# Second layer of a two-layer mixture kernel: engine orders that run across groups

## What was changed

All eight groups now run through one loop body per engine, in which `prev` is the tail of the group before, `this` the group itself and `more`/`ahead` the next ones; a ninth body holds the last tail. `main` is parted into `base` and `first_slot`, which other products may come between. The adapter inputs are split first and then masked: VectorE multiplies the high and the low halves of up and gate together by the spread mask, read from PSUM, in place of a copy, four masks and four splits. The tail takes the product of `down_A` with the mix of both slots in place of the product with the second slot, and the second mask becomes the difference that goes with it; so only the first slot's values are split. The gathered rows are multiplied by their shares on ScalarE and added by VectorE, in halves of a group in place of quarters. The copy of the router's logits moves from VectorE to ScalarE. The number of matmuls stays.

```diff
 # VectorE
-    def mask_u(g, q, a, b):
-        ...
-            V.tensor_tensor(um[:, n % 2, :], ua[:, n // 2, :], mk[:, q, n % 2, :], ALU.mult).then_inc(um_done, 1)
+    def split_ua(g, j):
+        dve.wait_ge(ua_hi, 2 * g + j + 1)
+        V.tensor_tensor(ual[:, j, :], pf[:, j, :], uah[:, j, :], ALU.subtract).then_inc(ua_lo, 1)
+    def mask_u(g, i):
+        dve.wait_ge(bc_done, spread_at(g, i))
+        dve.wait_ge(ua_lo, 2 * g + 2)
+        reach(dve, (base_done, delta_done)[i], g * C1)
+        chosen = pf[:, SPREAD_BANK[i], :].unsqueeze(1).broadcast_to([P, 2, G])
+        V.tensor_tensor(uh[:, i, :, :], uah[:, :, :], chosen, ALU.mult).then_inc(u_done, 1)
+        V.tensor_tensor(ul[:, i, :, :], ual[:, :, :], chosen, ALU.mult).then_inc(u_done, 1)
...
+    def body(t, q, prev, this, more, ahead):        # conditions left out
+        hidden(u, 5, 0); route_part(t, CUT1, ROUTE1)
+        weigh(u, 5, 0, p); weigh(u, 4, 1, p); split_ua(t, 1)
+        hidden(u, 5, 1); mix(u, 4); weigh(u, 5, 1, p)
+        mask_u(t, 0); mix(u, 5); mask_u(t, 1)
+        mask_t(u, 0, p); combine(g, 1); mask_t(u, 1, p)
+        hidden(t, 0, 0); join_t(u); weigh(t, 0, 0, q); hidden(t, 1, 0); split_t(u)
+        weigh(t, 1, 0, q); hidden(t, 0, 1); weigh(t, 0, 1, q); add(u)
+        hidden(t, 1, 1); mix(t, 0); weigh(t, 1, 1, q); mix(t, 1); split_x(g)
+        hidden(t, 2, 0); mask_adapters(g); weigh(t, 2, 0, q); split_adapters(g); combine(t + 2, 0)
+        hidden(t, 2, 1); hidden(t, 3, 0); weigh(t, 2, 1, q); weigh(t, 3, 0, q); mix(t, 2)
+        split_y(g, p); hidden(t, 3, 1); weigh(t, 3, 1, q); mix(t, 3)
+        route_part(g, 0, 1); hidden(t, 4, 0); route_part(g, 1, 1 + SUB); split_ua(g, 0)
+        route_part(g, 1 + SUB, EXP1); weigh(t, 4, 0, q); route_part(g, EXP1, MASKS1)
+        hidden(t, 4, 1); route_part(g, MASKS1, CUT1)
 # TensorE
-    main(t, 5, q); turn(g); delta(t, 4); spread(g, 0); accumulate(t, 3); spread(g, 1)
-    delta(t, 5); spread(g, 2); down(t, last, 0); spread(g, 3); accumulate(t, 4); spread(g, 4); down(t, last, 1)
+    def body(t, q, prev, this, more, ahead):        # conditions left out
+        base(t, 0, q); delta(u, 5); turn(t); down_a(u, 3, 1); down_a(u, 4, 0)
+        spread(t, 1); spread(t, 0); down_a(u, 5, 0); base(t, 1, q); down_a(u, 4, 1)
+        spread(t, 2); first_slot(t, 0); spread(t, 4); first_slot(t, 1); down_a(u, 5, 1); spread(t, 3)
+        down(u, 0, 0, this)
+        for c in range(1, C1):
+            down(u, 0, c, this); down(u, 1, c - 1, this)
+        delta(t, 0); down(u, 1, C1 - 1, this); delta(t, 1); down_b(u)
+        base(t, 2, q); turn_x(g); base(t, 3, q); first_slot(t, 2); adapters(g); down_a(t, 0, 0)
+        delta(t, 2); first_slot(t, 3); project(g); delta(t, 3); base(t, 4, q); router(g, 1 - q)
+        first_slot(t, 4); turn_logits(g); lora_a(g, 1 - q, 0); lora_a(g, 1 - q, 1)
+        down_a(t, 1, 0); delta(t, 4); down_a(t, 0, 1); base(t, 5, q); down_a(t, 2, 0)
+        first_slot(t, 5); down_a(t, 3, 0); down_a(t, 1, 1); down_a(t, 2, 1)
...
+    def down_a(t, c, i):
+        pe.wait_ge((c_lo, mix_lo)[i], chunk(t, c))
...
+        part = (ch[r(c), c % 2, :], cl[r(c), c % 2, :]) if i == 0 else (mh[r(c), c, :], ml[r(c), c, :])
+        mm3(pe, pa[:, i, :], w(W1_BLK + c * BLK1 + 2 * D + 2 * P, P, c), part, ...)
 # ScalarE
+    def scale(g, h):
+        for n in range(2):
+            reach_then(act, y_in[n], 16 * (4 * g + 2 * h + 2), act_passed)
+        for b in range(2):
+            for k in range(2):
...
+                last = nc.scalar.activation(yg[:, b, k, :], yg[:, b, k, :], ACT.Copy, scale=share)
+        last.then_inc(scaled, 1)
...
+    split_c(t, 0); silu(t, 0, 1); split_c(t, 1); scale(t + 2, 0); silu(t, 1, 1)
...
 # GpSimd
-                        sub(cl[r(c), c % 2, i, :], s[r(c), c % 2, i, :], ch[r(c), c % 2, i, :], c_lo)
+                    sub(cl[r(c), c % 2, :], s[r(c), c % 2, 0, :], ch[r(c), c % 2, :], c_lo)
```

More of the change, by code:

```diff
@@ L1098, in _ @@
                 over_turns(pool, body)
-EVENTS = [(0, 0)] + [e for c in range(1, C1) for e in ((c, 0), (c - 1, 1))] + [(C1 - 1, 1)]
-NE = len(EVENTS)
-AT = {e: n for n, e in enumerate(EVENTS)}
+GATHER_HALVES = 2
 def phase_3(nc, A, big, signals):
@@ L1243, in _ @@
                 sp.dma_start(sel[:, :], A["sel_1"]).then_inc(idx_in, 16)
[L1244 to L1253, removed]
+                store_x1(0)
+                load(1)
+                over_groups_ahead(sp, body)
                 sp.wait_ge(x1_stored, 16 * NG)
@@ L1292, in prepare_c, with turn_logits @@
                     last.then_inc(lt_done, 1)
-                    for k in range(KD):
-                        last = mm3(pe, pf[:, 0, :], w(W1_UA + k * P), (yh[:, q, k, :], yl[:, q, k, :]), k == 0, k == KD - 1)
-                    last.then_inc(ua_done, 1)
+                def turn_logits(g):
                     reach_then(pe, lt_copied, g + 1, pe_passed)
@@ L1312, in turn, with spread, base @@
                     last.then_inc(turned_done, 1)
-                def spread(g, n):
+                def spread(g, i):
                     pe.wait_ge(turned_copied, g + 1)
[L1317 to L1322, removed]
-                              start=True, stop=True).then_inc(bc_done, 1)
[L1325 to L1329, removed]
+                    if i == 0 and isinstance(g, int) and g == 0:
+                        pe.wait_ge(idx_in, 32)
+                    if i == 1:
+                        pe.wait_ge(ua_lo, 2 * g + 2)
+                    if i == 2:
+                        pe.wait_ge(u_done, 4 * g + 2)
+                    if i == 3:
+                        pe.wait_ge(spread_copied, copied_at(g, 1))
+                    if i == 4:
+                        pe.wait_ge(spread_copied, copied_at(g, 2))
+                    pe.matmul(pf[:, SPREAD_BANK[i], :], sel[:, i * P:(i + 1) * P], cT[:, :],
+                              start=True, stop=True).then_inc(bc_done, 1)
+                def base(t, c, q):
+                    reach(pe, m1_done, chunk(t, c - 2))
                     o = W1_BLK + c * BLK1
@@ L1333, in main, with lora_b, first_slot @@
                             mm3(pe, pair[c % 2][j][:, :], w(o + (j * KD + k) * P), (yh[:, q, k, :], yl[:, q, k, :]), k == 0, False)
+                def lora_b(c, i, done):
+                    o = W1_BLK + c * BLK1
+                    for j in range(2):
+                        last = mm3(pe, pair[c % 2][0 if c == C1 - 1 else j][:, :], w(o + 2 * D + j * P),
+                                   (uh[:, i, j, :], ul[:, i, j, :]), False, True)
+                    last.then_inc(done, 1)
+                def first_slot(t, c):
@@ L1334, in main @@
                     if c == 0:
[L1335 to L1338, removed]
+                        pe.wait_ge(u_done, 4 * t + 2)
+                    lora_b(c, 0, base_done)
                 def delta(t, c):
-                    pe.wait_ge(m_done, event(t, c, 0))
@@ L1343, in delta @@
[L1343 to L1350, removed]
+                    pe.wait_ge(m0_done, chunk(t, c))
+                    if c == 0:
+                        pe.wait_ge(u_done, 4 * t + 4)
@@ L1351, in accumulate @@
+                    lora_b(c, 1, delta_done)
+                def down_a(t, c, i):
+                    pe.wait_ge((c_lo, mix_lo)[i], chunk(t, c))
                     if c == 0:
                         reach(pe, t_masked, 2 * t)
[L1353 to L1376, removed]
-                        block(0, 1)
-                        return
-                    for c in range(2, C1 - 1):
-                        block(0, c)
-                    accumulate(t, C1 - 1)
-                    if not last_group:
-                        pe.wait_ge(bc_copied, N_SEL1 * (t + 2))
-                    for c in range(C1 - 1):
-                        block(1, c)
-                    for o in range(KD):
-                        last = block(o, C1 - 1)
-                    last.then_inc(down_done, 1)
@@ new lines, in down_a, with out, tokens, down @@
+                    part = (ch[r(c), c % 2, :], cl[r(c), c % 2, :]) if i == 0 else (mh[r(c), c, :], ml[r(c), c, :])
+                    mm3(pe, pa[:, i, :], w(W1_BLK + c * BLK1 + 2 * D + 2 * P, P, c), part,
+                        c == 0, c == C1 - 1).then_inc((a0_done, a1_done)[i], 1)
+                def out(b):
+                    return pf[:, b // 2, (b % 2) * D:(b % 2 + 1) * D]
+                def tokens(a, b):
+                    return a[:, b * P:(b + 1) * P]
+                def down(t, o, c, more):
+                    pe.wait_ge(mix_lo, chunk(t, c))
+                    if c == 0 and more:
+                        pe.wait_ge(spread_copied, copied_at(t + 1, (4, 3)[o]))
+                    for b in (2 * o, 2 * o + 1):
+                        last = mm3(pe, out(b), (tokens(mh[r(c), c, :], b), tokens(ml[r(c), c, :], b)),
+                                   w(W1_BLK + c * BLK1 + 2 * D + 3 * P, D, c), c == 0 and b % 2 == 0, False)
+                    if o == 1:
```

(276 more changed lines are left out.)

392 lines of the change are left out of this document (143 added, 249 removed).

## The program it belongs to

```python
gate_logits = jnp.einsum('bsd,ed->bse', x, gate_w)
topw, sel = jax.lax.top_k(gate_logits, TOP_K)                  # TOP_K = 2
topw = jax.nn.softmax(topw.astype(jnp.float32), axis=1)        # over the sequence
base_up = xt @ w_up.T                                          # 256 -> 704
base_gate = xt @ w_gate.T
for e in range(NUM_EXPERTS):
    c = jnp.sum(jnp.where(sf == e, wf, 0.0), axis=1)
    lo_up = LORA_ALPHA * (xt @ up_A[e].T @ up_B[e].T)          # rank 16
    lo_gate = LORA_ALPHA * (xt @ gate_A[e].T @ gate_B[e].T)
    h_e = jax.nn.silu(base_up + lo_up) * (base_gate + lo_gate)
    ch = c[:, None] * h_e
    mixed_h = mixed_h + ch
    lora_down = lora_down + LORA_ALPHA * (ch @ down_A[e].T @ down_B[e].T)
out = mixed_h @ w_down.T + lora_down
```

## Baseline

| | |
|---|---|
| median of three runs | 1373.67 us (1371.03 to 1375.52) |
| profiled execution, its span | 1373.0 us |
| TensorE busy | 1221.2 us (89%) |
| VectorE busy | 789.2 us (57%) |
| GpSimd busy | 538.3 us (39%) |
| ScalarE busy | 468.5 us (34%) |

### Profiler output for the unedited kernel

One profiled execution on the slowest core, in us unless ns is written; L12 is line 12 of the kernel. 1 busy time (PEld: TensorE's weight loads), 2 busy tenths in 40 slices (PEclk: granted clock), 3 DMA queues, 4 the chain that ended last, 5 costly groups with the idle time before them and its releaser, 6 DMA issues. The chain is left out here.

```text
span 1373.0 us, 19807 instructions
## 1 busy us (share of the span) xinstructions
PE 1221.2 (89%) x5842; PEld 968.6 (71%) x5843; DVE 789.2 (57%) x1565; ACT 468.5 (34%) x887; POOL 538.3 (39%) x526
## 2 busy tenths in 40 slices
PE   6999999999999938999993699989798988989897
PEld 5787877878787726878872467767576766767676
DVE  4345345353543655555552577686767677785854
ACT  3332322323223213333330343443434343443522
POOL 0222223232222307556523254554535354552534
PEclk9999999999999958999995799989999999999999
DMA  5000000100000014444433101102010201101000
GB/s 191 24 20 28 24 24 23 43 28 23 23 28 24 5 28 118 128 117 120 118 78 98 62 24 39 54 8 77 16 62 23 69 23 38 54 8 46 0 31 16
DMA packets 52148, 67.44 MB, mean 49 GB/s; under 512 B 5819, under 2 KB 44497, under 8 KB 52049
## 3 DMA queue, kind: packets, MB, share of 16 engines
q1 hardware_dynamic: 45569, 49.00, 11.2%
q0 software_dynamic: 6528, 17.83, 4.7%
HBM read 44.79 MB, written 22.02 MB: 49 GB/s over the span
## 5 line engine op out<-in xcount | busy, mean ns | idle before, releaser
L1720 POOL TENSOR_TENSOR p_cl<-p_s,p_ch 128x512 fp32r<-128x512 f32 x96 | 142.1, 1496 | 247.6 <-ACT p_ch L1506 247.3
L826 POOL TENSOR_TENSOR p_hl<-p_s,p_hh 128x512 fp32r<-128x512 f32 x64 | 84.0, 1313 | 350.9 <-ACT p_hh L584 350.9
L675 DVE TENSOR_TENSOR p_s<-p_s,p_pair 128x512 f32<-128x512 f32 x64 | 43.9, 687 | 151.3 <-ACT p_s L579 150.2
L579 ACT ACTIVATE p_s<-p_pair 128x512 f32<-128x512 f32 x64 | 38.3, 598 | 233.7 <-PE p_pair L108 233.7
L1638 DVE TENSOR_TENSOR p_s<-p_s,p_pair 128x512 f32<-128x512 f32 x96 | 65.8, 685 | 79.8 <-ACT p_s L1501 78.2
L1501 ACT ACTIVATE p_s<-p_pair 128x512 f32<-128x512 f32 x96 | 56.5, 597 | 160.3 <-PE p_pair L108 160.2
L106 PE MATMUL p_pair<-w_xl,w_wh 128*128 128x512 f32 x256 | 102.2, 399 | 0.0
L107 PE MATMUL p_pair<-w_xh,w_wl 128*128 128x512 f32 x256 | 101.3, 396 | 0.0
L108 PE MATMUL p_pair<-w_xh,w_wh 128*128 128x512 f32 x256 | 101.1, 395 | 0.0
L106 PE MATMUL p_pair<-p_yl,w_wh 128*128 128x512 f32 x176 | 74.8, 425 | 26.7 <-DVE p_s L1638 26.2
L1740 POOL DMA_INDIRECT w_xraw<-y,p_places x64 | 67.7, 1058 | 57.9 <-DVE p_xc L1586 39.8
(11 more groups left out here) (317 smaller groups left out, 3407.3 us busy)
## 6 DMA issues: line engine op xcount, KB each, us to landing
y<-p_yb SPq DMA_DIRECT2D x72, 128.0 KB, 1.8
p_stage<-w SPq DMA_DIRECT2D x36, 121.5 KB, 2.5
w_xraw<-xT SPq DMA_DIRECT2D x8, 512.0 KB, 3.7
h<-p_rows SPq DMA_DIRECT2D x8, 512.0 KB, 3.2
p_xc<-x SPq DMA_DIRECT2D x8, 512.0 KB, 4.4
x<-p_xc SPq DMA_DIRECT2D x8, 512.0 KB, 3.0
p_yo<-x SPq DMA_DIRECT2D x8, 512.0 KB, 3.9
out<-p_yo SPq DMA_DIRECT2D x8, 512.0 KB, 3.0
```

Source lines behind the costliest of these rows:

```text
L826: nc.gpsimd.tensor_tensor(hl[:, c % RING, :], s[:, c % 2, :], hh[:, c % RING, :], ALU.subtract).then_inc(h_lo, 1)
L1720: nc.gpsimd.tensor_tensor(out, a, b, ALU.subtract).then_inc(sem, 1)
```

## Forecast, written ahead of the run

TensorE was taken to bound the kernel: 62.5 us of work plus 6.5 us of waits and slow clock make 69 us a group against 75; 6 us times seven groups, 42 us, off 1373.7 gives about 1332 us, range 1310 to 1356.

## Timing with the edit

The edit saved 4.7% of the run time.

The changed kernel took 1309.5 us (1307.6 to 1309.9) against 1374.6 us in the same session: a ratio of 0.953, 95% interval 0.951 to 0.955, 65 us saved.

The account below looks back on a forecast made before the run.

Parts of the forecast that it names:

- That TensorE bounds the layer, and that only its waits and slow clock could be saved: Second layer: TensorE busy 67 to 70 of a group's 75 to 77 us; matmuls unchanged, 12.5 us lost per group.
- That new matmuls would fill the hand-over between two groups: Next group's first base products and last group's down projection surround the routing's end and the spreads, filling TensorE's gaps.
- That 6.5 us of waits and slow clock would stay in each group, because VectorE still runs the routing and the masks in line: Per group: routing still precedes freeing a PSUM pair, adapters' mask the first adapter product; 6.5 us left, 69 against 75.
- The work itself: TensorE's work per group: 49.5 us of 512-column matmuls, 10 of 256-column ones, transposes about 3; 62.5 us in 75.
- the remainder: The 6.5 us of waits and slow clock left in each group, giving 69 us against 75.
- GpSimd's relief only as fewer splits: GpSimd loses half its splits of weighted hidden values and all of the adapter masks' splits; no separate size given.
- That the start loses about 4 us, that the earlier base products repay it, and that the end stays: Start, gathers in halves scaled on ScalarE: may lose about 4 us, repaid by earlier first base products; end unchanged.

## Review

### Why the prediction came out too high

The forecast was 1332 us, from 69 us a group in place of 75; measured were 1309.5 us.

*That TensorE bounds the layer, and that only its waits and slow clock could be saved:* right. In six groups in the middle of the layer the same 1915 matmuls took 458.5 us before and 386.8 us after. Of the 71.7 us, 45.9 were idle time, all of it gone, and 25.8 the same work busy longer, most of it by a mean granted clock of 0.95 that became 1.00.

*That new matmuls would fill the hand-over between two groups:* right. With the first two base products alone put back ahead of their adapter products the kernel took 1347.3 us, 38 us more than the changed kernel, and TensorE's idle time in the six groups was 15.9 us in place of none.

*That 6.5 us of waits and slow clock would stay in each group, because VectorE still runs the routing and the masks in line:* this is the step that failed. None stayed. In the six groups TensorE had no wait, at 64.5 us a group: 12 us a group were saved, where 6 were forecast. The work itself was estimated nearly right (62.5 us, 2 us low); the remainder was a guess with no row behind it. The group before was set low too: 75 us, the shorter of two groups, and 76.4 over six. The forecast counted GpSimd's relief only as fewer splits, and did not ask what else GpSimd's time held up. In the old orders, with the second slot's splits and the waits for them left out, the kernel took 1327.3 us, 46 us less; with as many GpSimd subtractions put back into results that nothing waits for, 1364.7 us. VectorE's mask, with both inputs in SBUF, took 1.91 us before, 1.23 us without the splits and 1.80 us with the subtractions put back, and its routing 8.9, 6.5 and 8.9 us a group. So VectorE's line that was to hold TensorE was slow in good part because of GpSimd, and the change shortens it: the routing takes 6.5 us a group, and the mask now reads PSUM, at 1.21 us for twice the elements.

*That the start loses about 4 us, that the earlier base products repay it, and that the end stays:* failed. The first transposes waited 23.4 us for gathered rows, 16.7 before. The first base products started as early as before (768.5 against 769.2 us) but did not repay it: ScalarE's copy of the first routing weights stood behind a scaling that waited for gathered rows, and TensorE waited 7.8 us there. Between 719 and 800 us it ran 127 matmuls, 159 before. With that order alone changed the kernel took 1302.9 us, 6.7 less. The first addition of a residual came 15.1 us later than before, and the stretch after the seventh was 9.1 us shorter. This took from the gain, so the forecast total came nearer the measured one than its 6 us a group deserved.

The main cause of the 65 us: TensorE no longer waits in a steady group and runs its unchanged work at full clock, and two things do most of it, matmuls that fill the hand-over and GpSimd's shorter list. Undone alone they cost 38 us (1347.3) and 12 us (1321.3, with nine subtractions per group put back whose results nothing reads); undone together the kernel took 1371.2 us, and some 62 us are gone. They overlap: in the six groups they cost 28.8 and 6.5 us alone and 43.1 together. Slack in TensorE's list hides a slow release, and a quick release needs little slack. Two things stay open. Of the 71.7 us of six groups, the two undone together gave back 43.1, and the rest of the 62 came from the start and the end; which of the change's other parts hold the remaining 28.6 us of the six groups was not tried. The mask that reads PSUM and no longer waits for a split of GpSimd's is one of them, and it was never undone. And GpSimd acts through VectorE's longer operations and through its own list, behind which the mask waited 12.1 us in some 400 us before, 1.2 without the second splits and 9.7 with the subtractions put back; these were not separated.

The mechanism beside it: in the six groups before, VectorE's weighting by the token's share, with both inputs in SBUF, took 0.69 us in the 61 cases that started outside a GpSimd subtraction and 1.45 us on average in the 11 that started during one. The Trainium skill, in "SBUF — State Buffer", section "Who interferes with whom", states that a VectorE instruction with two SBUF inputs contends with a GpSimd instruction that reads SBUF, and that one with at most one SBUF input, outside the two-port modes, does not. By that rule, moving the mask's second input to PSUM takes it out of GpSimd's way. The traces agree: the mask from PSUM took 1.21 us with GpSimd's load put back and without it, and the gate multiplication from PSUM 0.68 us in every kernel, also where it started during a subtraction.

### What to carry to other kernels

Where a bound engine waits on another's chain, look at what makes that chain slow before leaving it a remainder: where operations last longer than their kind does elsewhere in the same trace, what another engine ran beside them points to the engine to relieve. Filling the gap and shortening the chain are no separate gains to be added; undo each alone and both together before crediting either. Count the slower work with the waits: here 45.9 us of waits came with 25.8 us of the same work busy longer, and both went together. In an in-order engine, keep a step that the next stage needs ahead of a step that waits for a transfer.

### What was not expected of the hardware

A VectorE cast of 128x8 numbers took 1.59 us on average in the kernel before, 0.36 us with six GpSimd subtractions fewer per group, 1.60 us with them put back and 0.17 us in the changed kernel: in the kernel before it lasted about as long as one of GpSimd's subtractions (1.3 to 1.5 us). Where the subtractions stand matters as well as how many there are: in the changed kernel with nine more of them, GpSimd as busy as before, the cast took 0.56 us. What holds a cast, which has one input only, was not tested.

It also goes the other way: in the kernel before, from 850 us on, the 26 GpSimd subtractions that started together with or during one of VectorE's masks, weightings or mixes that itself took its plain 0.69 us lasted 1.71 us on average, the other 118 1.34 us.
